# Residual state in a 64-wide sign basis, and two normalisations without centring products

## The edit

`turn` is an orthogonal and symmetric 64x64 matrix of signs over 8 (twice on the diagonal of a 128x128 one). The weights and biases that write `h` (projection, output of the recurrence, output of the network) are multiplied by it, so that `h` is held in the turned basis. Its first axis is 8 times the mean, so taking the mean off is leaving that axis out: the weights that read `h` are multiplied by `turn` with that axis zeroed, and the averaging matrices have a zero for it. The centring products, their evictions, and in the second norm the split into two parts are gone; the average of the squares is one fp32 product there. In the first norm ScalarE squares six tiles and VectorE ten, straight from `h`; VectorE scales all tiles after its part of the folding; the spreading goes in five groups in place of eight. At the end of the network the four transpositions of a tile become four products with `turn`. Three more 128x128 products and one more column product join the folding.

```diff
-    c[:, C_CENT64:C_CENT64 + 128] = eye - bd
-    c[:, C_MEAN64:C_MEAN64 + 128] = bd
+    signs = np.ones((1, 1), np.float32)
+    for _ in range(6):
+        signs = np.kron(signs, np.array([[1, 1], [1, -1]], np.float32))
+    turn = np.kron(np.eye(2, dtype=np.float32), signs / 8)
+    centred = (np.arange(128) % 64 != 0).astype(np.float32)
+    c[:, C_TURN:C_TURN + 128] = turn
+    c[:, C_TURN_CENT:C_TURN_CENT + 128] = turn * centred[None, :]
+    c[:, C_MEAN64:C_MEAN64 + 128] = bd * centred[:, None]
...
-    c[0:64, C_PICK64 + 30] = 1.0 / 64
-    c[64:128, C_PICK64 + 34] = 1.0 / 64
+    c[1:64, C_PICK64 + 30] = 1.0 / 64
+    c[65:128, C_PICK64 + 34] = 1.0 / 64
...
-            pe.wait_ge(proj_in, 16)
-            for n in (W_V, W_PROJ):
-                last = pe.transpose(m.bank[1][:, 128 * n:128 * n + 128], m.wt[:, n, :], ident)
-            last.then_inc(turned, 1)
+            pe.transpose(m.bank[1][:, 128 * W_V:128 * W_V + 128], m.wt[:, W_V, :], ident).then_inc(turned, 1)
             turn_x(m, B, pe, 1, 1, m.bank[AV_ODD])
             pe.wait_ge(vec_in, 16 * 3)
             pe.matmul(m.bank[2][:, 0:64], m.rows, ident[0:64, 0:64], start=True, stop=True).then_inc(small, 1)
+            pe.wait_ge(small_out, 1)
+            pe.wait_ge(proj_in, 16)
+            pe.wait_ge(turn_in, 16)
+            pe.matmul(m.bank[1][:, 128 * W_PROJ:128 * W_PROJ + FEAT], m.wt[:, W_PROJ, :], turn[:, 0:FEAT], start=True, stop=True)\
+                .then_inc(turned, 1)
             pe.wait_ge(taken, 1)
-            pe.wait_ge(small_out, 1)
             product_sums(m, pe, m.bank[3], (D_PROJ,)).then_inc(small, 1)
...
-        ident, cent = (m.const[:, c:c + 128] for c in (C_IDENT, C_CENT128))
-        w_in = W_IN - W_FIN0
-        jobs = [(m.wt[:, n, :], ident, False) for n in range(W_FIN0, W_C0)]
-        jobs[w_in] = (ident, m.wt[:, W_IN, :], False)
+        ident, cent, turn = (m.const[:, c:c + 128] for c in (C_IDENT, C_CENT128, C_TURN))
+        jobs = [(m.wt[:, n, :], turn if n in (W_OUT0, W_OUT1, W_FOUT) else ident, False) for n in range(W_FIN0, W_C0)]
...
         if s == 2 * groups + 2:
             pe.wait_ge(self.weights, groups)
-            product_sums(m, pe, self.odd, (D_B0, D_C0, D_C1, D_B1, D_OUT)).then_inc(self.small, 1)
+            turn0 = m.const[:, C_TURN_CENT:C_TURN_CENT + 128]
+            for n, (w, mv) in enumerate(((turn0, m.wt[:, W_FIN0, :]), (turn0, m.wt[:, W_FIN1, :]), (m.wt[:, W_IN, :], turn0))):
+                pe.matmul(self.odd[:, 128 * n + 128:128 * n + 256], w, mv, start=True, stop=True)
+            product_sums(m, pe, self.odd, (D_B0, D_C0, D_C1, D_B1, D_OUT, D_BO)).then_inc(self.small, 1)
         if s == 2 * groups + 3:
+            pe.wait_ge(self.small_out, 2)
...
             dve.wait_ge(self.small, 2)
-            dve.tensor_copy(m.dvec[:, D_B0:D_OUT + 1], self.odd[:, D_B0:D_OUT + 1])
+            dve.tensor_copy(m.wt[:, W_IN, :], self.odd[:, 384:512]).then_inc(self.small_out, 1)
+            dve.tensor_copy(m.wt[:, W_FIN0:W_FIN1 + 1, :].rearrange("p n c -> p (n c)"), self.odd[:, 128:384])
+            dve.tensor_copy(m.dvec[:, D_B0:D_BO + 1], self.odd[:, D_B0:D_BO + 1])
...
-            D_OUT: [(ident, v(V_OUT)), (w(W_OUT0), v(V_LB1)), (w(W_OUT1), v(V_LB1))]}
+            D_OUT: [(turn, v(V_OUT)), (w(W_OUT0), v(V_LB1)), (w(W_OUT1), v(V_LB1))],
+            D_BO: [(turn, v(V_BO))]}
...
+    AHEAD = 3
     h = m.h[:, :, :].rearrange("p c r -> p (c r)")
     y = m.y.rearrange("p (g c i) -> p c g i", c=COLS, i=SEG_ROWS)
-    buf = m.big2[:, 0:4 * NT].rearrange("p (n c) -> p n c", c=NT)
-    square, rstd = buf[:, 0:2], buf[:, 2:4]
+    buf = m.big2[:, 0:5 * NT].rearrange("p (n c) -> p n c", c=NT)
+    square, rstd = buf[:, 0:3], buf[:, 3:5]
...
     with m.nc.Block() as block:
         @block.tensor
         def _(pe):
-            def out_product(t, q):
-                at_least(pe, N.added, t - 1)
-                for p in range(HALF):
-                    half = slice(64 * p, 64 * p + 64)
-                    last = pe.matmul(b_x[q % 2][half, :], m.wt[:, W_OUT0 + p, half],
-                                     m.wide1[:, CPT * t:CPT * t + CPT, BROWS * p:BROWS * p + BROWS], start=True, stop=True)
-                last.then_inc(N.summed, 1)
-            def centre(t, q):
-                at_least(pe, N.added, t + 1)
-                at_least(pe, N.scaled, t - 3)
-                pe.matmul(b_c[q][:, :], w(C_CENT64), h[:, bass.ds(t * NT, NT)], start=True, stop=True)\
-                    .then_inc(N.centred, 1)
-            def variance(t, q):
-                at_least(pe, N.rest, t + 1)
-                at_least(pe, N.log, t - 1)
-                mean_product(m, pe, b_v[q % 2][:, :], 0, q % 2).then_inc(N.variance, 1)
-            def slot(s, q):
+            for s in range(-AHEAD, TILES):
                 if within(s, TILES):
-                    variance(s, q)
-                if within(s + 4, TILES):
-                    out_product(s + 4, q)
-                if within(s + 3, TILES):
-                    centre(s + 3, (q + 3) % 4)
-            one_by_one(slot)
+                    pe.wait_ge(N.squared, s + 1)
+                    at_least(pe, N.log, s - 1)
+                    pe.matmul(b_v[s % 2][:, :], mean, square[:, s % 3, :], start=True, stop=True).then_inc(N.variance, 1)
+                t = s + AHEAD
+                if within(t, TILES):
+                    at_least(pe, N.added, t - 1)
+                    for p in range(HALF):
+                        half = slice(64 * p, 64 * p + 64)
+                        last = pe.matmul(b_x[t % 2][half, :], m.wt[:, W_OUT0 + p, half],
+                                         m.wide1[:, CPT * t:CPT * t + CPT, BROWS * p:BROWS * p + BROWS], start=True, stop=True)
+                    last.then_inc(N.summed, 1)
         @block.scalar
         def _(act):
-            def slot(s, q):
+            act.preload_act_table_set("natural_log_exp_and_others")
+            for s in range(-2, TILES):
+                t = s + 2
+                if within(t, TILES):
+                    act.wait_ge(N.added, t + 1)
+                    at_least(act, N.variance, t - 2)
+                    act.activation(square[:, t % 3, :], tile(t), ACT.Square).then_inc(N.squared, 1)
                 if within(s, TILES):
-                    at_least(act, N.variance, s + 1)
+                    act.wait_ge(N.variance, s + 1)
                     at_least(act, N.scaled, s - 1)
-                    act.activation(rstd[:, q % 2, :], b_v[q % 2][:, :], ACT.Ln, bias=m.eps[:, :]).then_inc(N.log, 1)
+                    act.activation(rstd[:, s % 2, :], b_v[s % 2][:, :], ACT.Ln, bias=m.eps[:, :]).then_inc(N.log, 1)
                     act.wait_ge(N.log, s + 1)
-                    act.activation(rstd[:, q % 2, :], rstd[:, q % 2, :], ACT.Exp, scale=-0.5).then_inc(N.rstd, 1)
-                if within(s + 3, TILES):
-                    at_least(act, N.centred, s + 4)
-                    at_least(act, N.rest, s + 2)
-                    act.activation(square[:, (q + 1) % 2, :], b_c[(q + 3) % 4][:, :], ACT.Square).then_inc(N.squared, 1)
-            act.preload_act_table_set("natural_log_exp_and_others")
-            over_tiles(act, slot)
-        def split(eng, s, q):
-            at_least(eng, N.squared, s + 3)
-            at_least(eng, N.variance, s + 1)
-            q1 = q % 2
-            stand_apart(eng, m.apart)
-            eng.tensor_copy(m.halves[:, 0, q1, :], square[:, q1, :]).then_inc(N.rounded, 1)
-            at_least(eng, N.rounded, s + 3)
-            eng.tensor_tensor(m.halves[:, 1, q1, :], square[:, q1, :], m.halves[:, 0, q1, :].bitcast(m.F32),
-                              ALU.subtract).then_inc(N.rest, 1)
-        @block.gpsimd
-        def _(pool):
-            def slot(s, q):
-                if within(s + 2, TILES):
-                    split(pool, s, q)
-            over_tiles(pool, slot)
+                    act.activation(rstd[:, s % 2, :], rstd[:, s % 2, :], ACT.Exp, scale=-0.5).then_inc(N.rstd, 1)
         @block.vector
         def _(dve):
-            def slot(s, q):
+            for s in range(-AHEAD, TILES):
+                t = s + AHEAD
+                if within(t, TILES):
+                    dve.wait_ge(N.summed, t + 1)
+                    dve.scalar_tensor_tensor(tile(t), b_x[t % 2][:, :], m.dvec[:, D_OUT:D_OUT + 1], tile(t),
+                                             ALU.add, ALU.add).then_inc(N.added, 1)
                 if within(s, TILES):
-                    at_least(dve, N.rstd, s + 1)
-                    by_group = lambda v: v.rearrange("p (c g i) -> p c g i", c=CPT, i=SEG_ROWS)
-                    dve.tensor_tensor(y[:, bass.ds(s * CPT, CPT)], by_group(b_c[q]), by_group(rstd[:, q % 2, :]),
+                    dve.wait_ge(N.rstd, s + 1)
+                    dve.wait_ge(N.added, s + 1)
+                    dve.tensor_tensor(y[:, s * CPT:s * CPT + CPT], by_group(tile(s)), by_group(rstd[:, s % 2, :]),
```

(159 more changed lines are left out.)

## The program it belongs to

```python
# x: (4, 4096, 64).  N(h) = (h - mean(h)) / sqrt(var(h) + 1e-5) over the 64 features
h = window_attention(x) @ proj_w.T + proj_b           # 8x8 windows, 8 heads, rotary positions
h = h + recurrent(N(h))                               # below
h = h + ffn(N(h))
return h

def recurrent(x):                                     # 2 layers, hidden size 128
    x = x @ in_W.T + in_b
    for l in range(2):
        bx = x @ B_W[l].T + B_b[l];  dx = x @ D_W[l].T + D_b[l]
        hs = scan(lambda s, b: tanh(s @ A_W[l].T + b), bx)
        x = layernorm(x + hs @ C_W[l].T + C_b[l] + dx, ln_w[l], ln_b[l])
    return x @ out_W.T + out_b

def ffn(x):                                           # each run of 256 tokens has one expert
    h = relu(x @ Wi.T + bi)
    for l in range(2):
        h = relu(h @ Ws[l].T + bs[l] + h @ Wr[l, e].T + br[l, e] + h)
    return h @ Wo.T + bo
```

## Where the time went without the edit

| | before |
|---|---|
| time, median of 3 runs (lowest to highest) | 760.67 us (759.89 to 762.02) |
| time of the profiled execution, its span | 761.0 us, 759.2 us |
| PE, DVE, ACT, POOL busy in the span | 92%, 60%, 58%, 35% |
| first norm: last logarithm on ACT (L1132) starts, first state of the recurrence (L1595) starts | 279.86 us, 282.18 us |
| second norm: first product (L930) starts, first product of the network (L1765) starts | 599.42 us, 647.29 us |
| second norm, mean of one: ACT square, logarithm, exponential | 598, 682, 631 ns |
| second norm, mean of one: DVE addition (L1000), DVE scaling (L995) | 744, 692 ns |
| first norm, mean of one: ACT square read from SBUF (L1147), DVE eviction (L1168) | 630, 690 ns |

### Profiler output for the unedited kernel

The page is one execution under the profiler, slowest core; times in us unless marked ns, Lnnn a source line. Parts: engine busy times, 40 slices in busy tenths (PEclk is TensorE's granted clock), DMA queues, the critical chain, the costliest instruction groups (busy, mean ns, idle before and its releaser), DMA issues. The chain is left out here.

```text
span 759.2 us, 22838 instructions
## 1 busy us (share of the span) xinstructions
PE 700.4 (92%) x8977; PEld 468.5 (62%) x8977; DVE 458.5 (60%) x744; ACT 442.5 (58%) x861; POOL 264.6 (35%) x284
## 2 busy tenths in 40 slices
PE   4599999999997989999999969997999798899997
PEld 3366666666655569667666969994555233466664
DVE  3499899999997552247769600002888545255555
ACT  2267777777765547433333647774888667444442
POOL 2978989898980153000000000000000077222220
PEclk9699999999999999999999989999999899799999
DMA  3032222332000263023343300000000000011111
GB/s 93 2 90 81 63 71 83 117 90 69 28 30 2 44 143 54 2 54 64 74 94 95 74 16 1 1 1 1 1 0 1 0 0 1 0 44 42 41 42 57
DMA packets 55067, 33.51 MB, mean 44 GB/s; under 512 B 25067, under 2 KB 51289, under 8 KB 55001
## 3 DMA queue, kind: packets, MB, share of 16 engines
q1 hardware_dynamic: 52086, 31.72, 16.1%
q10 hardware_dynamic: 2914, 0.84, 0.5%
HBM read 20.49 MB, written 4.72 MB: 33 GB/s over the span
## 5 line engine op out<-in xcount | busy, mean ns | idle before, releaser
L1585 ACT ACTIVATE big<-bank,dvec 128x128 f32 x256 | 87.7, 366 | 90.9 <-PE bank L1509 86.4
L977 POOL CAST halves<-big 128x512 fp32r<-128x512 f32 x16 | 9.8, 612 | 317.0 <-ACT big L966 316.7
L1509 PE MATMUL bank<-big,wt 128*128 128x128 f32 x504 | 99.4, 299 | 0.4 <-ACT big L1585 0.4
L1515 PE MATMUL bank<-big,wt 128*128 128x128 f32 x464 | 91.5, 280 | 0.8 <-DVE wt L411 0.8
L775 ACT ACTIVATE big<-bank 128x1024 f32<-128x1024 f32 x64 | 65.6, 1025 | 41.5 <-PE bank L604 41.5
L704 DVE TENSOR_REDUCE big<-bank 128x16 f32<-128x1024 f32 x64 | 78.0, 1219 | 10.3 <-PE bank L591 10.1
L591 PE MATMUL bank<-big 32*64 32x256 f32 x1024 | 71.5, 394 | 13.1 <-POOL big L828 9.1
L1509 PEld LDWEIGHTS bank<-big,wt 128*128 128x128 f32 x504 | 72.7, 191 | 17.4 <-ACT big L1585 4.4
L707 DVE TENSOR_TENSOR big<-bank,big 128x1024 f32<-128x1024 f32 x64 | 78.4, 1225 | 3.8
L1515 PEld LDWEIGHTS bank<-big,wt 128*128 128x128 f32 x464 | 72.2, 197 | 1.0 <-DVE wt L411 0.9
L1778 PEld LDWEIGHTS bank<-big 128*128 128x128 f32 x256 | 47.0, 194 | 31.9 <-ACT big L1805 13.7
(11 more groups left out here) (172 smaller groups left out, 1360.9 us busy)
## 6 DMA issues: line engine op xcount, KB each, us to landing
big<-spread_mix SPq DMA_DIRECT2D x16, 512.0 KB, 6.2
big<-big SPq DMA_DIRECT2D x56, 128.0 KB, 2.0
big<-in_x SPq DMA_DIRECT2D x32, 128.0 KB, 2.5
big<-spread_in SPq DMA_DIRECT2D x16, 256.0 KB, 6.0
out<-big SPq DMA_DIRECT2D x32, 128.0 KB, 1.7
experts<-in_L_ffn_Wr SPq DMA_DIRECT2D x4, 512.0 KB, 4.4
const<-in_consts ACTq DMA_DIRECT2D x1, 450.0 KB, 4.4
spread_in<-wt ACTq DMA_DIRECT2D x8, 32.0 KB, 5.0
```

Of the source, the lines that this page charges most:

```text
L1509: pe.matmul(self.bank[g][k % 2], self.w_a, state, start=False, stop=True).then_inc(done[g], 1)
L1515: pe.matmul(self.bank[g][par], self.w_b[g], x, start=True, stop=False)
L1585: act.activation(self.state_at(k, g), self.bank[g][par], self.m.ACT.Tanh, bias=self.bias).then_inc(ready[g], 1)
```

## A guess before measuring

TensorE was taken to bound every stage the change touches. First norm -13 us, second norm -10 us, network +7 us and about +1 us ahead of the attention made -15 us: 745.5 us, between 739 and 754 us.

## On the chip

Slower: a run takes 2.1% more time than it did.

| | before | after |
|---|---|---|
| median (lowest to highest) | 761.35 us (759.89 to 763.05) | 777.06 us (776.26 to 779.81) |
| ratio, 95% interval | | 1.0208 (1.0181 to 1.0235) |
| profiled execution, its span | 761.0 us, 759.2 us | 779.8 us, 777.9 us |

What follows compares the result with a forecast made beforehand.

Steps and rivals of the forecast that it cites:

- a closing product at 0.24 us: Network: a 128-column fp32 product, 0.11 us more than a transposition, 64 times on the critical engine, sum +7 us.
- way to the other side: New end products near 0.4 us (+17 us), first norm keeps 5 us, second -6 us: 768 us; slower by over 0.3%: 0.05.
- 24 warm steps: Recurrence: they cover the later tiles' VectorE scaling (about 0.65 us a tile) and late DMA groups; only the first is delayed.
- 16 centring products: First norm: they go, at about 1.0 us each, 16 us off TensorE; sum for the stage -13 us.
- gave 3 us back: First norm: three extra folding products, one more VectorE copy wait and the start behind ScalarE's first squares cost about 3 us.
- Second norm: One fp32 product replaces centring and two halves: 2.1 us a tile, 7 us saved, some 3 us at the ends, sum -10 us.
- Ahead of the attention: Before the attention: preparing the turned projection adds about 1 us.

## Afterwards

### Why the prediction was wrong

The forecast was 745.5 us, 15 us less than before; measured were 777.06 us, 31.6 us more than forecast. In the profiled executions the network missed its forecast by 13.2 us, the recurrence by 11.1 us and the first norm by 7.9 us, the other two stages by under 1 us each.

- **Main cause.** The kernel became 15.7 us slower (761.35 to 777.06 us) above all because the four closing products of each network tile, which replaced four transpositions, load their stationary operand with a step of 16 bytes. With transpositions put back alone (output left in the turned basis), the kernel took 755.1 us in place of 777.1 us; with the same products over neighbouring columns (output rows in another order) 760.3 us, a load of 128x128 fp32 weights then taking 191 ns in place of 327 ns and a product 0.245 us in place of 0.46 us. So the step costs 16.8 us of the 22.0 us. The Trainium skill, in "SBUF — State Buffer", section "Door 1: The DMA port swizzle", says that accesses within a 16-byte line of SBUF run at full speed and that each new line costs extra; here every element read is in a new line, and the trace agrees: the load took 1.7 times as long (327 to 191 ns). The same note of the Trainium skill counts a stride of 4 fp32 elements as free; this one was not. No run tried another step, so that the line is the reason, and not steps in general, is not shown. How the transposition, with the same step in its data, gets by with one load of about 204 ns is not explained by any run.
- **The step that failed.** The prediction put a closing product at 0.24 us, half of a 256-column product, 0.11 us over a transposition, and called that +7 us over 16 tiles. For the products as such this is right: over neighbouring columns a product took 0.245 us and the network 6.7 us more than with transpositions. The estimate was scaled from products whose stationary operand lies contiguous, and the step of four in the diff was not priced. That term is 14.2 us in the network's stage, 16.8 us by the medians. The prediction's way to the other side had nearly this number (near 0.4 us a product, 17 us), but as a limit of two loads for any such product, which the contiguous run disproves; that its 17 us lie near the measured loss is luck.
- **The second cause, not foreseen at all: about 10 us in the recurrence.** The prediction put this stage at nothing, because 24 warm steps (steps of the recurrence that run ahead of the ones that count) cover VectorE's late scaling and the late DMA groups. The late scaling itself held nothing up: with the preparation of the experts moved ahead of it, it still began at 307.8 us, and TensorE did not wait for it. What stood behind it in VectorE's program did. The spread in groups of five tiles landed at 309.8 us; the preparation of the experts, 6.3 us, ran after their scaling; the mixing's first eviction came at 319.2 us and TensorE stood 6.6 us, and the granted clock was 0.50 from 318 to 324 us. With the preparation moved ahead of the late scaling the kernel gained 9.9 us (767.2 us); with groups of two, whose last tiles were scaled at 294 us, 5.9 us (771.2 us). In the kernel before, GpSimd scaled and VectorE had prepared the experts by 290 us: the move of one job between engines chained two that had been independent.
- **First norm: -5.1 us, not -13 us.** The prediction took the 16 centring products off TensorE's time at 1.0 us each and gave 3 us back, as if what is left kept its speed. The products did go, but the granted clock of the stage fell from 0.95 to 0.65, and TensorE stood still in it for 3.9 us in place of 1.6 us. What is left there is loads, 32-column and single-column products and pauses: from 264 to 276 us TensorE was busy 11.85 of 12 us at a clock of 0.53, and the same single-column products took a median of 352 ns in place of 250 ns. Constant speed is the step that failed. A mean of 0.65 is 70% of the 27.7 us at half clock; by estimate that costs up to 10 us, where it had been up to 2 us before, so the clock and the pauses together are large enough for the 7.9 us that are missing. With a 256-column product whose result nobody reads in each of the 16 slots the granted clock was 0.89 in the one execution profiled, and the 7.7 us of added work lengthened the stage by 3.1 us only; of the 4.6 us between them 2.9 us were shorter pauses. Two other executions of that kernel were 10 us longer. So that the missing products let the clock fall is likely and not shown, and the reason of the 1.9 us pause stays open.
- **Second norm: right.** -10 us forecast, -9.3 us measured. A tile went from 2.53 to 2.06 us (2.1 us forecast), which is 7.5 us over 16 tiles (7 us forecast); the rest, at the ends, is 1.8 us (3 us forecast).
- **Ahead of the attention: +1.9 us in the profiled execution, +1 us forecast.** The first product of the attention moved by 0.7 us (13.69 to 14.37 us). In the six other kernels, which share this part with the changed one, the first norm began between 246.5 and 248.3 us, on both sides of the 247.4 us before, so nothing beyond that 0.7 us is shown.

With both causes taken out at once the kernel took 750.2 us, 1.4% under the kernel before and inside the forecast range of 739 to 754 us; the gains in the norms were there, and the two causes hid them. That kernel writes the rows of the output in another order, and what putting them in order would cost was not measured: of the kernels with the right output, the fastest one with the change is the 767.2 us one, still 0.8% over the kernel before.

### What to carry to other kernels

When an operand keeps its access pattern but the instruction around it changes, price the pattern anew: here a transposition and a product read the same tile, and only the product's loads were slow at the step of four, 327 ns in place of 191 ns from neighbouring columns. When a job moves to another engine, list what stands behind it in that engine's program and who waits for that; late data then delays everything in line, here by a wait of 6.6 us. And when large products are removed from a stretch that keeps only small ones, look for the granted clock of such stretches before taking the saving at full size: of 13 us forecast, 5.1 us came.

### What the runs showed of the hardware

- A load of 128x128 fp32 weights took 191 to 195 ns from contiguous columns and 327 ns at a step of 16 bytes, both in the network's stage at a granted clock of 0.97. In the first norm, at half clock, contiguous loads took 333 ns: the step cost about as much as the half clock.
- TensorE can be nearly all busy and be granted half its clock: 11.85 of 12 us busy at 0.53, in a stretch of loads and products of 1, 32 and 128 columns (kernel after, 264 to 276 us).
- With GpSimd idle beside it, VectorE added 128x2048 fp32 from SBUF in 2.28 us; in the kernel before, where GpSimd was scaling during 1.2 us of it, the same addition took 3.37 us (282.00 us; GpSimd's scaling from 280.68 to 283.21 us), and so did the second one (286.65 us; GpSimd's from 285.38 to 287.88 us).
- DMAs that spread rows over 64 partitions landed 13.4 us after their issue at 640 KB and 6.7 us at 256 KB, two at a time (medians, kernel after).
